# Ranking read from PSUM, norms on ScalarE, and idle TensorE products in a fused attention kernel

## The diff under test

Six things are altered. (1) The ranking reads the routing weights from PSUM; ScalarE's copy to SBUF goes, and the bias `br` enters through a row of ones in the product. The two feed-forward products, which overwrite that bank, come after the whole ranking. (2) The three layer norms that make `xa`, `xf` and the input of stage D are applied by ScalarE (scale and bias), with two small GpSimd steps more for the bias; two masked norms of `xpad` and the norm of stage B stay on VectorE. (3) The column product of the image resize writes four 32-row parts, and the grid is made in one VectorE step, not four. (4) In the first pair the projection order is first tile, key and value, then the other tiles, and the inverse norms of the key and the first tile have a sequence of their own ahead of the rest. (5) The rotation of queries and keys is one GpSimd addition with a swapped operand, not a subtraction and an addition of half the columns each; the sine table carries the signs. (6) TensorE makes products into an unused bank ahead of 29 steps of the first two pairs. All `MERGE` orders are new.

```diff
+A_ORDER = [..., "xT2", "route", "rank1", "rank2", "rank3", "h1a", "h1b", "y", "h"]
...
+B_FIRST = ["ln", "xs", "xT", "q00", "q01", "sq00", "kv", "sq01", "sqk", "rot0", "rotk", "rms0", "mk", "q10", "q11", "m0", "hi0",
+           "kk", "kTh", "kTl", "rot1", "lo0", "sq10", "sq11", "q20", "q21", "sq20", "sq21", "rot2", "rms"] \
...
+WARM = {("A", "rows", 0): 6, ("A", "cols", 0): 1, ("A", "xT1", 0): 18, ("A", "s01", 0): 3, ("A", "s2", 0): 2, ("A", "ctx", 0):
+        1, ("A", "xT2", 0): 45, ("A", "route", 0): 2, ("A", "h1a", 0): 17, ("A", "h1b", 0): 8, ("A", "y", 0): 2, ("A",
+        "rows", 1): 4, ("A", "cols", 1): 1, ("A", "tok", 1): 1, ("B", "xT", 0): 8, ("A", "xT1", 1): 9, ("A", "ctx",
+        1): 9, ("B", "kTh", 0): 6, ("B", "q20", 0): 2, ("A", "xT2", 1): 15, ("A", "h1a", 1): 10, ("B", "tq10", 0): 1,
+        ("A", "route", 1): 2, ("B", "tq03", 0): 2, ("A", "h1b", 1): 3, ("B", "S2", 0): 1, ("B", "q01", 0): 2, ("B",
+        "q11", 0): 2, ("B", "tq02", 0): 4}
...
+        idle = p01[:, 0, 0:2, :].rearrange("s h t -> s (h t)").bitcast(BF16)
...
-                for o in range(4):
-                    m = slice(32 * o, 32 * o + 32)
-                    ins = ve.tensor_tensor(grid[m, :, :, :], f[m, :, o, :].unsqueeze(3).broadcast_to([32, 2, 8, 8]),
-                                           cs("own_j")[m, :].unsqueeze(1).unsqueeze(1).broadcast_to([32, 2, 8, 8]), ALU.mult)
+                ve.tensor_tensor(grid, f.unsqueeze(3).broadcast_to([P, 2, 8, 8]),
+                                 cs("own_j").unsqueeze(1).unsqueeze(1).broadcast_to([P, 2, 8, 8]), ALU.mult).then_inc(a_vec, 1)
...
+            rt = bA[:, 0:2 * T].rearrange("q (b t) -> q b t", b=2)
+
             def a_rank1(p):
-                ve.wait_ge(a_act, after(A_ACT, p, "route"))
+                ve.wait_ge(a_pe, after(A_PE, p, "route"))
...
+            def b_rms0(p):
+                if p.n == 0:
+                    b_rms(slice(0, NT + NH), "ssqk", 0, None)(p)
+
+            def b_rms_all(p):
+                b_rms(slice(NT + NH, NT * NQK), "ssq21" if p.n == 0 else "ssqk", len(RMS), lambda p: (p.n + 1) * len(RMS))(p)
...
+            def shift(nm, mv, rs, sem_pool, names, p, rstd_name):
+
+                gp.wait_ge(sem_pool, after(names, p, rstd_name))
+                gp.tensor_tensor(nm[:, :], nm[:, :], rs[:, :], ALU.mult).then_inc(sem_pool, 1)
...
             def rotate(a, b):
 
-                gp.tensor_tensor(a[:, :, 0], a[:, :, 0], b[:, :, 1], ALU.subtract)
-                return gp.tensor_tensor(a[:, :, 1], a[:, :, 1], b[:, :, 0], ALU.add)
+                return gp.tensor_tensor(a, a, b[:, :, ::-1], ALU.add)
...
+            def normalise(dst, src, rs, nm, done):
+
+                for t in range(NT):
+                    ins = ac.activation(dst[:, t, 0:D], src[:, t, :], ACT.Identity, scale=rs[:, t:t + 1], bias=nm[:, t:t + 1])
+                ins.then_inc(done, 1)
...
+            def warmed(key, step):
+
+                def f(p):
+                    for _ in range(WARM.get((key[0], key[1], p.n), 0)):
+                        mm(bank[BANK_E[1]][:, :], idle[:, 0:P], idle, True, True)
+                    step(p)
+                return f
```

More of the change, by code:

```diff
@@ L37 @@
 MASK_COLS = dict(mask01=128, mask2=192, b01=128, b21=64, b22=64, a01=128, a21=128, a22=128)
-SHAPE_COLS = dict(rope=192, iota=32, before=384)
-FIRST_COLS = dict(ident=128, resize=128, own_j=8, tok=64, tokb=64)
-WEIGHT_COLS = dict(wo01=512, wo2=512, w1=256, w2=128, wr=128, br=1, b1=2, b2=64, qn=64, kn=64,
+SHAPE_COLS = dict(rope=288, iota=32, before=384)
+FIRST_COLS = dict(ident=128, resize=32, own_j=8, tok=64, tokb=64)
+WEIGHT_COLS = dict(wo01=512, wo2=512, w1=256, w2=128, wr=128, b1=2, b2=64, qn=64, kn=64,
                    rout=32, rb=32, e1=512, e2=256, e2b=64)
@@ L55 @@
 WEIGHT_AT, WEIGHT_N = offsets(WEIGHT_COLS)
-A_VEC = ["grid", "tok", "sums1", "stats1", "xn1", "recip", "ctx", "sums2", "stats2", "xn2", "wcol", "equal", "rank", "wsel",
+A_VEC = ["grid", "tok", "sums1", "stats1", "pad", "recip", "ctx", "sums2", "stats2", "wcol", "equal", "rank", "wsel",
          "y", "yw", "h"]
-A_POOL = ["var1", "rstd1", "var2", "rstd2", "hx"]
+A_POOL = ["var1", "rstd1", "shift1", "var2", "rstd2", "shift2", "hx"]
 A_PE = ["rows", "cols", "tok", "xT1", "s01", "s2", "ctx", "xT2", "route", "h1a", "h1b", "y"]
-A_ACT = ["rows", "xT1", "p01", "p2", "xT2", "route", "h1a", "h1b"]
@@ L63 @@
[L63 to L66, removed]
+A_ACT = ["rows", "xn1", "xT1", "p01", "p2", "xn2", "xT2", "h1a", "h1b"]
+B_VEC = (["sums", "stats", "xn", "hi", "xs", "r00", "r01", "ssq00", "rk", "ssq01", "ssqk", "r10", "r11", "khi", "klo", "ssq10", "ssq11",
+          "r20", "r21", "ssq20", "ssq21"],
+         ["sums", "stats", "xn", "hi", "xs", "r00", "r01", "ssq00", "r10", "ssq01", "r11", "ssq10", "r20", "ssq11",
+          "r21", "ssq20", "rk", "ssq21", "ssqk", "khi", "klo"])
@@ L67 @@
+RMS = ["ms", "shift", "seed"] + [f"{s}{n}" for n in range(3) for s in ("ny", "nx", "n")]
+B_POOL = (["var", "rstd", "rot0", "rotk", "kw", "km", "m0", "rot1", "lo0", "rot2", "m1", "lo1", "m2", "lo2"],
+          ["var", "rstd", "rot0", "rot1", "rot2", "rotk", "kw", "km", "m0", "m1", "lo0", "m2", "lo1", "lo2"])
 B_ACT = ["hi0", "hi1", "hi2"]
-RING_Q = ["xT", "q00", "q01", "q10", "q11", "q20", "q21", "kv", "kTh", "kTl"] \
-    + [f"tq{t}{i}" for t in range(NT) for i in range(4)]
-D_VEC = ["h", "sums", "stats", "xn", "logits", "top", "index", "indexf", "onehot", "off", "out"]
@@ L71 @@
-D_POOL = ["var", "rstd"]
+RING_Q = (["xT", "q00", "q01", "kv", "q10", "q11", "kTh", "kTl", "q20", "q21"] + [f"tq{t}{i}" for t in range(NT) for i in range(4)],
+          ["xT", "q00", "q01", "q10", "q11", "q20", "q21", "kv", "kTh", "kTl"] + [f"tq{t}{i}" for t in range(NT) for i in range(4)])
+D_VEC = ["h", "sums", "stats", "logits", "top", "index", "indexf", "onehot", "off", "out"]
+D_POOL = ["var", "rstd", "shift"]
 D_PE = ["y0", "y1", "y2", "xT", "logits", "oneT", "h0", "h1", "h2", "h3", "out"]
-D_ACT = ["xT", "oneT", "h0", "h1", "h2", "h3"]
+D_ACT = ["xn", "xT", "oneT", "h0", "h1", "h2", "h3"]
@@ L88, in __init__, with of @@
         self.n = base * 2 + n
+def of(names, pair):
+    return names[min(pair.n, 1)] if isinstance(names, tuple) else names
 def after(names, pair, name):
+    names = of(names, pair)
     return pair.n * len(names) + names.index(name) + 1
@@ L117 @@
     + [f"S{n}" for n in range(8, 16)] + ["mT2"]
-A_ORDER = ["rows", "cols", "tok", "ln1", "xn1", "xT1", "s01", "s2", "ctx", "ln2", "xn2", "xT2", "route", "rank1", "h1a", "rank2", "h1b",
-           "rank3", "y", "h"]
-W_ORDER = ["eye", "shr0", "mask", "shr1", "wq", "shr2", "shr3"]
+B_FIRST = ["ln", "xs", "xT", "q00", "q01", "sq00", "kv", "sq01", "sqk", "rot0", "rotk", "rms0", "mk", "q10", "q11", "m0", "hi0",
+           "kk", "kTh", "kTl", "rot1", "lo0", "sq10", "sq11", "q20", "q21", "sq20", "sq21", "rot2", "rms"] \
+    + [f"tq0{i}" for i in range(4)] + ["m1", "hi1", "lo1"] + [f"tq1{i}" for i in range(4)] + ["m2", "hi2", "lo2"] \
+    + ["S0", "S1", "S2", "S3", "mT0", "S4", "S5", "S6", "S7", "mT1"] + [f"tq2{i}" for i in range(4)] \
+    + [f"S{n}" for n in range(8, 16)] + ["mT2"]
+A_ORDER = ["rows", "cols", "tok", "ln1", "xn1", "xT1", "s01", "s2", "ctx", "ln2", "xn2", "xT2", "route", "rank1", "rank2", "rank3", "h1a",
+           "h1b", "y", "h"]
+W_ORDER = ["eye", "shr0", "mask", "shr1", "wq", "shr2", "shr3"]
+WARM = {("A", "rows", 0): 6, ("A", "cols", 0): 1, ("A", "xT1", 0): 18, ("A", "s01", 0): 3, ("A", "s2", 0): 2, ("A", "ctx", 0):
[5 rows of a table added]
 STREAMS = {"W": [("W", x) for x in W_ORDER],
            "A": [("A", x) for x in A_ORDER],
-           "B": [("B", x) for x in B_ORDER if x[0] != "S" and x[:2] != "mT"],
+           "B": [[("B", x) for x in order if x[0] != "S" and x[:2] != "mT"] for order in (B_FIRST, B_ORDER)],
            "S": [("B", x) for x in B_ORDER if x[0] == "S" or x[:2] == "mT"],
@@ L173, in steps @@
     def steps(stream):
-        return ((Pair(0, n), chunks[x]) for n in range(PAIRS) for x in STREAMS[stream] if x in chunks)
+        return ((Pair(0, n), chunks[x]) for n in range(PAIRS)
+                for x in (STREAMS[stream][min(n, 1)] if stream == "B" else STREAMS[stream]) if x in chunks)
     streams = {name: steps(name) for name in STREAMS if name != "W"}
@@ L233, in early_fusion @@
         rsA = sb("rsA", [P, NT])
+        minus_one, nmA, nmD = sb("minus_one", [P, NT]), sb("nmA", [P, NT]), sb("nmD", [P, NT])
         xa = sb("xa", [P, NT, D + 1])
@@ L259, in early_fusion @@
         q_sb = sb("q_sb", [P, NT, NQK, D])
-        ssq = sb("ssq", [P, NT, NQK])
+        ssq = sb("ssq", [P, NT * NQK])
         nx = sb("nx", [P, NT * NQK])
@@ L315, in early_fusion @@
         b_vec, b_pool, b_act = sem("b_vec"), sem("b_pool"), sem("b_act")
+        rms_vec = sem("rms_vec")
+        idle = p01[:, 0, 0:2, :].rearrange("s h t -> s (h t)").bitcast(BF16)
+        set_idle = sem("set_idle")
         ring_pe, ring_act = sem("ring_pe"), sem("ring_act")
@@ L390, in _ @@
```

(127 more changed lines are left out.)

55 lines of the change are left out of this document (12 added, 43 removed), and 67 rows, old and new, of the table MERGE.

## What the kernel has to compute

```python
h = concatenate([haar_resize_tokens(x) @ W + b, txt], axis=1)
h = h + self_attention(layernorm(h))        # one head, no projections
x = layernorm(h)                            # stage A ends with this:
weights = x @ wr + br                       # routing weight of each token
_, idx = top_k(weights, T // 2)             # the first T//2 - 1 are used
y = gelu(x[idx] @ w1 + b1) @ w2 + b2        # times the weight, put back
h = h + (x + scatter(y * weights[idx]))
# stage B and C: 16 query heads, one key head, window of 128
q, k, v = split(layernorm(h) @ [wq; wkv].T)
q, k = rmsnorm(rope(q)) * qn, rmsnorm(rope(k)) * kn
h = h + softmax(mask(q @ k.T / 8)) @ v @ wo.T
# stage D: one of 32 small experts per token
h = h + relu(expert(layernorm(h), argmax(layernorm(h) @ router + rb)))
```

## Baseline

| | |
|---|---|
| median time, 3 runs | 582.63 us (580.71 to 585.87) |
| profiled execution, its own time | 583.62 us |
| its span | 581.8 us |
| TensorE busy | 502.2 us (86%) |
| VectorE busy | 417.8 us (72%) |
| ScalarE busy | 311.9 us (54%) |
| GpSimd busy | 234.7 us (40%) |
| 512-column score product (line 961, `qT,kl`), mean | 402 ns, 96 of them |
| TensorE's granted clock, mean of the core | 0.971 of full speed |
| chain that ended last, by engine | PE 47%, DVE 35%, ACT 9%, POOL 2% |

### Profiler output for the unedited kernel

The page is one execution under the profiler, slowest core; times in us unless marked ns, Lnnn a source line. Parts: engine busy times, 40 slices in busy tenths (PEclk is TensorE's granted clock), DMA queues, the critical chain, the costliest instruction groups (busy, mean ns, idle before and its releaser), DMA issues.

```text
span 581.8 us, 14569 instructions
## 1 busy us (share of the span) xinstructions
PE 502.2 (86%) x5920; PEld 386.4 (66%) x5920; DVE 417.8 (72%) x1291; ACT 311.9 (54%) x593; POOL 234.7 (40%) x217
## 2 busy tenths in 40 slices
PE   3457499879999899989998999899989999899845
PEld 2235277658867786778776877688767767777622
DVE  3669766996799769976997699957995697363220
ACT  1414346565667556766577565756575655454311
POOL 2316632554446342643454436354462446420000
PEclk9999999989999999999998999899999999999966
DMA  7000000000000000000000000000000000000000
GB/s 271 1 6 0 1 7 2 3 1 7 3 2 10 7 2 2 10 7 3 2 9 3 2 3 2 8 3 2 3 10 2 2 2 9 2 3 9 2 1 7
DMA packets 6450, 6.29 MB, mean 11 GB/s; under 512 B 4208, under 2 KB 5744, under 8 KB 6256
## 3 DMA queue, kind: packets, MB, share of 16 engines
q1 hardware_dynamic: 6384, 5.37, 3.0%
HBM read 4.31 MB, written 0.79 MB: 9 GB/s over the span
## 4 chain that ended last, share of the span: by engine, by line
PE 47%; DVE 35%; ACT 9%; POOL 2%; issue 2%; DMA 2%; SPq 1%; POOLq 0%; ACTq 0%; DVEq 0%
PE bank L961 38%; PE bank L979 10%; DVE eq L515 5%; DVE negm L631 4%; DVE q_sb L568 4%; DVE ssq L585 4%; DVE tb L568 4%; DVE on L648 3%; ACT qT L810 3%; POOL qs L793 2%; DMA p<-masks 2%; DVE eq L506 1%; ACT qs L810 1%; DVE eq L431 1%; DVE rec L644 1%
## 5 line engine op out<-in xcount | busy, mean ns | idle before, releaser
L631 DVE TENSOR_REDUCE negm<-bank 128x2 f32<-128x384 f32 (+1 forms) x128 | 79.2, 619 | 39.6 <-PE bank L961 38.4
L793 POOL TENSOR_TENSOR qs<-q_sb,qs 128x1024 fp32r<-128x1024 f32 x24 | 56.8, 2368 | 107.8 <-ACT qs L810 107.8
L919 ACT ACTIVATE p<-bank 128x512 f32<-128x512 f32 x112 | 66.0, 599 | 56.6 <-PE bank L961 55.4
L961 PE MATMUL bank<-kh,qT 128*128 128x128 f32 (+1 forms) x384 | 82.0, 323 | 0.0
L810 ACT ACTIVATE qT<-bank 128x512 fp32r<-128x512 f32 x96 | 54.3, 596 | 50.3 <-PE bank L979 49.9
L961 PE MATMUL bank<-vx,p 128*64 128x65 f32 x1536 | 68.8, 225 | 1.3 <-DVE on L648 1.2
L961 PEld LDWEIGHTS bank<-vx,p 128*64 128x64 f32 x1536 | 60.5, 138 | 13.9 <-issue 6.8
L756 POOL TENSOR_TENSOR q_sb<-q_sb,tb 128x512 f32<-128x512 f32 x24 | 36.5, 1519 | 74.3 <-DVE tb L568 74.3
L961 PEld LDWEIGHTS bank<-kh,qT 128*128 128x128 f32 x384 | 64.2, 199 | 2.1
L961 PE MATMUL bank<-sh_r,sh_l 128*128 128x512 f32 x112 | 53.2, 475 | 0.0
L644 DVE RECIPROCAL rec<-bank 128x4 f32<-128x4 f32 (+1 forms) x88 | 15.7, 179 | 48.4 <-PE bank L961 48.0
(11 more groups left out here) (158 smaller groups left out, 1122.9 us busy)
## 6 DMA issues: line engine op xcount, KB each, us to landing
wts<-weights SPq DMA_DIRECT2D x1, 1313.5 KB, 7.3
h<-txt SPq DMA_DIRECT2D x1, 672.0 KB, 8.4
img<-images SPq DMA_DIRECT2D x8, 72.0 KB, 1.9
q_sb<-wqkv SPq DMA_DIRECT2D x1, 576.0 KB, 9.7
sh_r<-mT SPq DMA_DIRECT2D x32, 4.0 KB
out<-o_sb SPq DMA_DIRECT2D x8, 64.0 KB, 1.9
p<-masks SPq DMA_DIRECT2D x1, 480.0 KB, 10.4
cst<-shapes SPq DMA_DIRECT2D x1, 304.0 KB, 3.8
```

What stands on the lines that cost most here:

```text
L631: ve.tensor_reduce(dst, src, AX_X, ALU.max, negate=True).then_inc(s_vec, 1)
L793: gp.tensor_tensor(qs[:, :, D:2 * D], ta[:, t, 0:NH, :], qs[:, :, 0:D].bitcast(F32), ALU.subtract).then_inc(b_pool, 1)
L919: ac.activation(dst.rearrange("s h t -> s (h t)"), bank[BANK_E[n % 2]][:, :], ACT.Exp).then_inc(e_act, 1)
L961: return pe.matmul(dst, lhsT, rhs, start=start, stop=stop, skip_group_check=True)
```

## On the chip

Run time went down by 4.9%.

The changed kernel takes 554.61 us (553.2 to 555.55), the kernel before 582.89 us beside it: a ratio of 0.9514, 95% interval 0.9476 to 0.9552. The profiled execution has a span of 551.4 us against 581.8. The kernel before was timed again beside the experiments, at 581.41 and 580.15 us; three of its 19 executions in the first of these two series were in a slow state of the chip, and the ratios leave them out.

The account below looks back on a forecast made before the run. Two limits were seen: TensorE, busy 57.52 us of 60 in steady pairs, and the head. Terms summed as 582.6 - 10 (pairs) - 11 (head) + 1 (tail) = 562.6; 561 us was predicted, range 550 to 572.

Parts of the forecast that it names:

- the head: Start of the kernel, TensorE busy 5.54 us in 50 to 60 us: 1 + 6 + 4 = 11 us to be won.
- the ranking's comparisons: Ranking in each pair: reading PSUM brings 1234 ns near 412, saving 4 x 0.82 = 3.3 us of VectorE per pair.
- The steady gain: Six steady pairs: of 6.9 us saved, only TensorE's 2.5 us idle can be kept; 1.6 us per pair, 10 us.
- The first pair's order: First pair: key and first-tile norms ahead of the other tiles bring the first scores forward by some 6 us.
- The idle products: Before 80 us: idle products bring 512-column products from 763 ns nearer 402; 4 us taken, of some 20 on the chain.
- The single rotation step: GpSimd's rotation: one wide step of about 2048 ns replaces two of 1506 ns, so 1 us per tile comes off.
- The norms: Each pair: nine small normalisations of about 0.31 us move from VectorE to ScalarE, 2.8 us of VectorE.
- The tail: End of the kernel: no gain; normalisation on ScalarE adds two small GpSimd steps, a loss under 1 us.
- The way to a slower kernel: Each pair: held PSUM bank delays feed-forward, ScalarE the exponentials; 1.5 us lost, start's gain halved, about 589 us; slower 0.02.

## Looking back

### Why the prediction was right, and which sizes were off

**The outcome.** 561 us was forecast, in a range of 550 to 572; 554.61 us came. The direction and the range hold, the sizes of several terms do not. In the profiled executions the head gave 14.0 us where 11 were forecast, the pairs behind it 16.6 where 10 were. In the head a term that was too small and two that were too large partly cancel.

**Main cause: the ranking's comparisons no longer wait for GpSimd.** They read the routing weights from PSUM, where they had read SBUF. With only their first operand moved back from PSUM to SBUF, everything else of the changed kernel kept, the time was 579.97 us and not 554.61, level with the kernel before (ratio 0.9991). A comparison of 0.41 us then lasts up to 2.65 us, until the GpSimd step beside it ends, and TensorE waits 2.28 us for it in a steady pair. In the old order it was the same at smaller cost: without the comparisons the kernel before took 567.89 us against 580.15, and the first four distances between pair ends were 58.8 to 59.0 us for 60.7 to 62.0. The prediction had read this from the trace of before: a comparison of 1234 ns where its twin took 412. It came to 414 ns, near the 412 of the forecast, and the first four of a pair's eight take 1.5 us together, where they took 4.8.

On the mechanism the Trainium skill, "SBUF — State Buffer", section "Who interferes with whom", says that a VectorE instruction with two SBUF inputs contends with a GpSimd instruction that reads SBUF, and one with at most one SBUF input, outside the modes that use two ports, does not. The traces agree: 409 to 414 ns with one operand in PSUM, beside GpSimd steps of 2.0 and 2.4 us, and 2.55 us with both in SBUF.

**The steady gain was undersized.** The forecast took 10 us over six pairs, arguing that TensorE, busy 57.52 us of 60, could give back only its idle time. The distances gave 16.6 us. The idle time itself was sized well: in a distance at full clock it went from 2.5 us to 0.9. What failed is the step from there to the gain, that nothing but idle time can be won, and it failed in three places.

First, TensorE's busy time is not fixed work. It fell from 58.2 to 57.1 us in that distance, with 746 products in place of 742. The comparisons did not do this. Here is the same distance in the changed kernel with its comparisons in SBUF, and in the kernel before without its comparisons:

```profile
206.30:266.50 60.20, 57.06 (x746) 45.70 (x745) 49.00 (x148) 38.27 (x80) 28.03 (x27) 1.00 0.02 5
203.60:262.60 59.00, 58.23 (x742) 45.55 (x741) 46.75 (x149) 38.89 (x74) 28.37 (x25) 1.00 0.02 5
```

The comparisons set the idle time (3.1 us against 0.9 in the new order, 2.5 against 0.8 in the old), and the busy time goes with the other parts, the new order of steps among them. A product of the mask rows (`sh_r,sh_l`) shows the same: its mean is 472 ns before and 438 after, 437 with slow comparisons in the new order and 473 without comparisons in the old. With nine steps put back on VectorE the same 746 products are busy 57.75 us. Which part shortens them was not separated.

Second, the clock. In the kernel before the granted clock fell to its lower level, 1.2 GHz, in the third and the fourth distance, each time right behind a pause of TensorE of 1.80 us at the end of a ranking. Windows of the kernel before:

```profile
302.00:308.00 6.00, 6.00 (x81) 3.87 (x78) 5.55 (x22) 5.92 (x7) 2.53 (x3) 1.00 0.09 19
308.00:314.00 6.00, 4.20 (x39) 3.10 (x38) 5.87 (x13) 3.84 (x7) 2.61 (x2) 0.89 0.00 0
314.00:320.00 6.00, 6.00 (x91) 5.33 (x90) 2.71 (x14) 3.89 (x12) 2.48 (x2) 0.83 0.01 3
```

The pause ahead of this fall, and one of the same length behind which no fall came:

```profile
311.98 0.66 PE L979 MATMUL bank<-fst,on 128*128 128x128 f32 x4 [1.80 <-DVE on L648]
...
435.88 0.55 PE L979 MATMUL bank<-fst,on 128*128 128x128 f32 x3 [1.80 <-DVE on L648]
```

These two distances are 61.9 and 62.0 us, the two before them, at full clock, 60.7. So about 1.2 us of each is the clock's. After the change the clock is low once, from 106.7 to 110.1 us, and then stays up to 529.9 us. That the pause brings the fall is argued from their order in time and not shown by a run.

Third, the last distance, 48.2 us before and 45.2 after, was not in the sum as such. No ranking runs there. The changed kernel with slow comparisons keeps its 45.1 us, with nine steps put back on VectorE it is 47.0; so some 1.8 of the 3.0 us hang on VectorE's load, and the rest is open.

**The first pair's order was undersized.** The forecast gave 6 us for the key and the first tile going ahead with norms of their own. With the old projection order and late norms put back in the first pair, the kernel took 564.7 us, 10.1 us more; its first score maximum came 11.1 us later and its first pair ended 12.1 us later. The argument was right: TensorE was starving, 1.10 us busy of 10 in 60 to 70 us with the old order. The size of "some 6 us" had no row behind it. By its length, up to 2.5 us of the 10.1 belong to a second sequence of inverse norms that this kernel has and the kernel before had not, which leaves some 7.6. The granted clock of 0.51 in that stretch is a cost beside the late scores that the forecast did not name; its share was not measured.

**The idle products were oversized.** These are products that only keep TensorE at its higher clock. 4 us were forecast; without them the kernel took 556.52 us, 1.9 us more. They do what was said of TensorE: the 512-column products of the projection went from 763 ns to 492, and without them are at 678. The step that failed is the price. The forecast put some 20 us of 512-column products on the chain before 80 us. That chain holds 22.9 us of line 961, which is every product; the twelve 512-column products of the projection there are 8.4 us in all. And part of what they save would be waited for elsewhere: without them the 128x384 products stand 7.6 us until VectorE's comparisons or ScalarE's activation are done.

The clock column hides how slow TensorE was in that head. It reads 1.00 for 50 to 60 us of the kernel before, yet the products there have the lengths of the lower level:

```profile
71.30 1.55 PE L961 MATMUL bank<-xaT,wts 128*64 128x384 f32 x4 [2.35 <-ACT h1T L830]
```

The same four products take 0.87 us at 245 us, and 0.87 us at 71 us after the change. The trace of the kernel before has no record of the clock ahead of 87.3 us, and a stretch without a record reads 1.00. So the mean clock of 0.971 before the change is too high. Without the idle products the changed kernel, too, runs at the lower level for most of its first 78 us (628 ns for a 512-column product at 44.6 and at 61.3 us, against 397), and it takes 1.9 us more in all.

**The single rotation step was oversized.** It was to cost the 2048 ns of the multiplication; it takes 2370 in the head and 2381 in the steady state, against 2 x 1.52 us, so 0.66 us per tile go and not 1.

**The norms.** 2.8 us of VectorE's time per pair were counted as leaving. With nine similar steps put back on VectorE (0.9 us of its busy time per distance) the changed kernel took 561.09 us, 6.5 us more, and a distance was 58.8 us for 58.0. They are part of the gain. That time is VectorE's records added up (nine of about 308 ns); three of them overlap to 0.8 us, so the nine were 2.4 us of busy time. With the comparisons in SBUF the same addition cost 2.2 us by the medians, but there the clock fell in more distances of the profiled execution without them than of the one with them, and at full clock a distance went from 60.2 to 61.1 us. So 0.8 to 0.9 us per distance is their price in both.

**The tail.** Up to 1 us of loss was forecast for the norm on ScalarE; the stretch behind the last pair's sum is 25.1 us against 24.9.

**The way to a slower kernel** that was named, feed-forward products standing behind a ranking that holds its bank, is real, but only with a slow ranking: with comparisons in SBUF the first feed-forward product stands 2.28 us in a steady pair and 4.27 us in the second. That is one reason why the comparisons in SBUF cost 25.4 us in the new order, twice the 12.3 us that leaving them out gives in the old; a lower clock in three distances is another. Put back one at a time the parts come to 25.4 + 10.1 + 6.5 + 1.9 = 43.9 us, more than the 28.3 us won: so the parts don't add, as the new order needs the fast ranking.

Not tried: the new order of steps without the other parts, the rotation and the single grid step by themselves, and in the old order the comparisons with one operand in PSUM.

### What to carry to other kernels

Where VectorE and GpSimd work side by side, compare the mean time of a VectorE step with its twin of the same shape elsewhere in the trace: a longer one with both operands in SBUF is waiting for GpSimd, and reading one operand straight from PSUM removed the wait here, and a copy. A mean over a few steps can hide it: 1234 ns were steps of 0.41 and 2.06 us. Price such a wait by who stands behind it, not by VectorE's load: taking the comparisons out gave 12 us in one order, and slowing them down cost 25 in another. The idle time of the busiest engine need not be the ceiling of what can be won: here its busy time and its clock changed as well. Check a clock of 1.00 against the length of a product that occurs elsewhere. In this head, feeding the first tile first was worth several times what the products were that only keep TensorE's clock up.

### What the runs showed of the hardware that was not expected

- A VectorE step over 3 columns, with both operands in SBUF, took 1144 ns beside a GpSimd step (1.13 to 1.28 us in seven of eight pairs), and 0.16 us when none was running.
- GpSimd's addition of two 1024-column operands takes 2381 ns, its multiplication by a broadcast column 2006 ns, and 512 columns of the rotation 1518 ns: nearly two thirds of the addition's time for half the elements, strided.
- TensorE at a busy share of 96% (58.2 us of 60.7) gave up 2.7 us per distance at full clock: 1.6 us of idle time and 1.1 us of busy time, with four products more.
- In the first 87 us of the kernel before the clock column reads 1.00 while four 128x384 products take 1.55 us, against 0.87 us later.
- A pause of TensorE of 1.6 to 1.8 us behind the comparisons of each pair from the fourth on was followed by a fall of the granted clock in some pairs and not in others.
